# Around the last output projection of an adaLN transformer block: when the Sqrt table is loaded, and where two tiles' residual and LayerNorm are worked out

## The chip, the cores and the metric

The kernel runs on the 8 cores of one Trainium2 chip, as one program with different data on each core. The cores don't talk to each other: each owns 256 of the 2,048 tokens (two tiles of 128, called `t` = 0 and 1) and computes the keys and values that it needs itself. The metric is the time of one execution on the device, in microseconds (us), of the slowest core.

## The reference

One block, all in fp32, with x of shape (1, 2048, 512) and the six modulation vectors of `mod = silu(c) @ wmod`:

```python
h = layernorm(x) * (1 + ca) + sa
x = x + ga * attention(h)           # 30 sliding-window heads, 2 global heads, width 64, RoPE
h = layernorm(x) * (1 + cb) + sb
g, u = h @ w_gate, h @ w_up         # 512 -> 2048
hs = keep_2_of_4_largest(silu(g) * u)
x = x + gb * (hs @ w_down)
```

attention(h) ends in `concat(heads) @ Wo.T + bo`. LayerNorm has no gain of its own, and eps is 1e-5. ga and gb are kept away from zero (at least 0.25 in size).

## The kernel before, in words

**Arithmetic.** Every large matmul is done in three passes of fp32r operands: each operand is split into a high part (a copy, made by ScalarE) and a low part (full minus high, made by GpSimd or VectorE), and hi*hi, hi*lo and lo*hi are summed in one PSUM bank. So each weight tile of 1 MB (a "unit" of 128 x 4 x 512 numbers) is loaded by a DMA of the SyncE queue, copied in two halves by ScalarE (`Weights.high`, L125) and subtracted in two halves by GpSimd (`Weights.low`, L137). For the units of `SHARED` VectorE makes the second low half (`low_beside`, L144).

**Order.** There is no scheduler: each engine's order is written out by hand, and engines wait for one another by semaphores. The weights stream in the order of `STREAM`: ..., O3, g0, u0, g1, u1, d0, g2, u2, d1, g3, u3, d2, d3 (O3 is the last quarter of Wo; g, u and d are the chunks of gate, up and down). The raw ring has two places, so d0 can be loaded once g1's low parts are made. The units from g2 on (`LOADED_LATE`) go to a ring of four that exists only in the FFN block.

**Two blocks.** `stage_attention` and `stage_ffn` are two instruction blocks. At the end of a block all engines meet (the barrier, L416) before the next begins. The attention block ends with the last quarter of the output projection, ("O", 3, t), for the two tiles: each is the sum of four parts of 3 matmuls (L833). Parts 0 and 3 come first, then part 1, then part 2, which needs the last head pair's output (`last_copied`, `last_sums`, `last_high`, `last_low`, L667, L1258, L673, L1264). For tile 0 VectorE then does, in this order: sum times gate into `ps_p[1]` (L1112), plus `x1` (L1271; GpSimd has put x + gate * the other quarters into `x1`, `gated_residual`, L516 and L518), the LayerNorm statistics (L1324, L1326), tile 1's `last_sums` and `last_low`, the reciprocal (L1330) after ScalarE's Sqrt (L752), and the normalized row `yacc` (L1332). TensorE transposes `yacc` (L1002) and only then does tile 1's part 2. VectorE does tile 1's residual, and scales and shifts tile 0's transposed row (L1338); ScalarE and VectorE split it in high and low (L755, L1343), and the block ends.

**Start of the FFN block.** TensorE does the gate chunk g0 of tile 0 (L1497), transposes tile 1's normalized row (`turn_second`, L1478), does u0 of tile 0, and then g0 and u0 of tile 1. VectorE does tile 1's statistics (L1579, L1581), reciprocal (L1583), normalized row (L1585), scale and shift (L1589) and low split (L1592), then u1's second low half (L144, `split(-1)`), and then gate times up of tile 0 (`members`, L1541) and its 2-of-4 choice (`select`: L1553, L1557, L1562, L1566; the magnitudes by ScalarE, L1423). ScalarE does tile 1's Sqrt (L1441), u1's high halves, the Silu of tile 0 (L1415, with a load of the Silu table ahead of it) and then tile 1's high split (L1448). GpSimd makes first low halves: u1, d0, g2, ...

Of the kernel before, what the change touches and what calls it, by code (L numbers as in the profile page):

```python
# [15 lines left out]
F32 = mybir.dt.float32  # L16
F32R = mybir.dt.float32r
BF16 = mybir.dt.bfloat16
ALU = mybir.AluOpType
# [4 lines left out]
P = 128  # L24
# [244 lines left out]
def stage_attention(nc, hold, wmod, x_groups, c_rep, rope, masks, bo_rep, w, modc, ident, own):  # L269


    with ExitStack() as keep:
# [75 lines left out]
        banks = [keep.enter_context(nc.psum_tensor(f"side{i}", [P, 512], F32)) for i in range(3)]  # L348
# [16 lines left out]
        mod_loaded, mod_done = [sem(f"mod_loaded{i}") for i in range(2)], sem("mod_done")  # L365
        z_step, y_step, n_step, n_std, n_turned = sem("z_step"), sem("y_step"), sem("n_step"), sem("n_std"), sem("n_turned")
# [49 lines left out]
        with nc.Block() as block:  # L416
            @block.sync
            def _(sp):
# [29 lines left out]
                for u in STREAM[STREAM.index("V1") + 1:]:  # L448
                    if u in LOADED_LATE:
                        break  # L450
                    w.load(sp, u)
# [3 lines left out]
            def _(pool):  # L455
# [302 lines left out]
            def _(pe):  # L758
# [10 lines left out]
                def side(u, chunks=(0, 1, 2, 3)):  # L769
# [67 lines left out]
                    last.then_inc(side_done, 1)  # L837
# [169 lines left out]
            def _(dve):  # L1007
# [258 lines left out]
                def residual(t):  # L1266

                    side(("O", OCTETS - 1, t))
                    dve.wait_ge(side_read, NUMBER["O", OCTETS - 1, t] + 1)
                    dve.wait_ge(z_step, 2 * t + 2)  # L1270
                    nc.vector.tensor_tensor(x1[:, t, :], ps_p[1][:, :], x1[:, t, :], ALU.add).then_inc(y_step, 1)  # L1271
# [60 lines left out]
                nc.vector.tensor_scalar(yacc[:, 0, :], x1[:, 0, :], mv[:, 0, 0:1], rstd[:, 0:1], ALU.subtract, ALU.mult).then_inc(n_step, 1)  # L1332
                residual(1)
# [10 lines left out]
        return x1, yacc, gates, ffn_hi, ffn_lo, eps  # L1344


def stage_ffn(nc, w, x1, y, gates, modc, hT_hi, hT_lo, eps, ident, out):

    with ExitStack() as ctx:
# [21 lines left out]

        ps_g = [bank(f"ps_g{t}") for t in range(OWN)]
        ps_u = [bank(f"ps_u{t}") for t in range(OWN)]
        ps_d = [bank(f"ps_d{t}") for t in range(OWN)]
# [6 lines left out]
        n_step, n_std, n_turned, n_scaled, n_high, n_low = [sem(f"f_n_{s}") for s in ("step", "std", "turned", "scaled", "high", "low")]  # L1381
        second = slice(P, 2 * P)
# [11 lines left out]
        with nc.Block() as block:  # L1394
            @block.sync
            def _(sp):
                for u in LOADED_LATE:
                    w.load(sp, u)
# [5 lines left out]
            @block.gpsimd  # L1404
            def _(pool):
                for u in SHARED:
                    w.low(pool, u, (0,))

            @block.scalar
            def _(act):  # L1410
# [30 lines left out]
                nc.scalar.activation(std[:, :], mv[:, 1:2], ACT.Sqrt, bias=eps[:, 0:1]).then_inc(n_std, 1)  # L1441
                split(-1)
# [21 lines left out]
            def _(pe):  # L1464
# [16 lines left out]
                def gate_up(n, kind, tiles=range(OWN)):  # L1481
# [3 lines left out]
                    for t in tiles:  # L1485
# [9 lines left out]
                        for a, b in ((hT_hi, hi), (hT_hi, lo), (hT_lo, hi)):  # L1495
                            for c in range(HC):
                                last = nc.tensor.matmul(out_bank[t][:, :], a[:, c, cols], b[:, c, :], start=(k == 0), stop=(k == 3 * HC - 1))  # L1497
                                k += 1
# [208 lines left out]
```

## Time and profile before

| | |
|---|---|
| median of 3 timed runs | 395.52 us (395.09 to 396.17) |
| the profiled execution | 395.55 us |
| span of its slowest core (core 1), first to last instruction | 393.8 us |
| spans of the 8 cores | 391.4 to 393.8 us |
| busy: TensorE 86%, VectorE 75%, ScalarE 59%, GpSimd 40% | of 393.8 us |
| the attention block's last VectorE instruction ends | 307.51 us |
| first matmul of the FFN block | 307.84 us |

The profile is one execution, and its rows are core 1's. PE is TensorE's matmuls, DVE is VectorE, ACT ScalarE, POOL GpSimd. Times of rows count from the span's start. A row of the timeline with "x4" joins four instructions in a row; a bracket behind it tells how long the engine was idle before it and who ended that.

### The profile page before, as it was taken

To read this page: it belongs to the slowest core of one execution; us is meant where nothing else is said; L and a number is where in the kernel's file an instruction comes from. 1 tells how busy PE (TensorE), PEld (TensorE's weight loads), DVE (VectorE), ACT (ScalarE), POOL (GpSimd) and SP (SyncE) were. 2 spreads that over 40 slices of the span, in tenths; PEclk is the share of its full clock that TensorE was granted. 3 is DMA by queue.
4 is the path that set the end of the run, shared out by engine and by line. 5 is a ranking of instruction groups with operands and counts; after the bars stand their busy time and mean duration, and the time that the engine had idled before them with its cause. 6 is when DMAs were issued, how large, how long until landed. Compare 5 with 4: busy or idle time off the path is not lost. (4 is left out here: it accounts for less than half of the span.)

```text
span 393.8 us, 5983 instructions; the slowest of 8 cores (391.4 to 393.8 us)
## 1 busy us (share of the span) xinstructions
PE 340.5 (86%) x1943; PEld 281.5 (71%) x1943; DVE 295.4 (75%) x747; ACT 230.9 (59%) x466; POOL 158.9 (40%) x95
## 2 busy tenths in 40 slices
PE   0338879889999999999999999999894798989996
PEld 0237767669678978888888888888783576778784
DVE  2796674753567679878997899978874489898974
ACT  3464755551577937688678768898762436363410
POOL 0054252631006622747264626565865224252200
PEclk9959997969999999999999999999997598988999
DMA  8997180200003075181108133524304580502001
GB/s 179 290 336 280 35 282 9 98 8 2 1 2 103 5 248 181 37 251 42 49 0 247 48 110 107 161 71 156 115 36 172 201 268 0 199 17 106 0 2 53
DMA packets 12127, 44.36 MB, mean 113 GB/s; under 512 B 1088, under 2 KB 4160, under 8 KB 8640
## 3 DMA queue, kind: packets, MB, share of 16 engines
q1 hardware_dynamic: 10944, 39.78, 30.8%
q10 hardware_dynamic: 1152, 4.19, 3.7%
q8 instruction: 16, 0.26, 0.3%
q14 instruction: 15, 0.12, 0.1%
HBM read 43.45 MB, written 0.52 MB: 112 GB/s over the span
## 5 line engine op out<-in xcount | busy, mean ns | idle before, releaser
L137 POOL TENSOR_TENSOR w_lo<-w_raw,w_hi 128x1024 fp32r<-128x1024 f32 (+1 forms) x39 | 89.0, 2300 | 75.5 <-ACT w_hi L125 75.5
L764 PE MATMUL side<-w_hi,hT_hi 128*128 128x512 f32 (+3 forms) x152 | 42.4, 403 | 8.1 <-DVE hT_lo L1118 7.0
L688 ACT ACTIVATE prob<-prob,negmax 128x256 f32<-128x256 f32 (+1 forms) x60 | 33.4, 560 | 15.5 <-DVE negmax L1215 15.5
L125 ACT ACTIVATE w_hi<-w_raw 128x1024 fp32r<-128x1024 f32 (+1 forms) x40 | 38.8, 1009 | 2.6 <-DMA w_raw<-wq 2.6
L764 PE MATMUL side<-w_lo,hT_hi 128*128 128x512 f32 (+3 forms) x152 | 39.1, 382 | 0.0
L764 PE MATMUL side<-w_hi,hT_lo 128*128 128x512 f32 (+3 forms) x152 | 38.3, 375 | 0.0
L1215 DVE CUSTOM_DVE_ANT_0 prob<-ps_s,mask_sb 128x256 f32<-128x256 f32 (+1 forms) x60 | 26.9, 486 | 12.0 <-PE ps_s L906 12.0
L764 PEld LDWEIGHTS side<-w_hi,hT_hi 128*128 128x128 f32 x152 | 26.4, 203 | 12.6 <-DVE hT_lo L1118 7.2
L782 PE MATMUL side<-ident,xg 128*128 128x128 f32 x64 | 13.3, 335 | 24.5 <-ACT xg L541 14.7
L764 PEld LDWEIGHTS side<-w_lo,hT_hi 128*128 128x128 f32 x152 | 28.7, 201 | 4.7
L647 ACT ACTIVATE pt_hi<-ps_p 128x512 fp32r<-128x512 f32 (+2 forms) x44 | 21.4, 523 | 17.9 <-PE ps_p L926 17.9
L764 PEld LDWEIGHTS side<-w_hi,hT_lo 128*128 128x128 f32 x152 | 28.4, 199 | 4.8
L479 POOL TENSOR_TENSOR k_tok<-rope_parts 128x512 f32<-128x512 f32 (+1 forms) x12 | 14.7, 1222 | 42.0 <-DVE rope_parts L1040 42.0
L782 PEld LDWEIGHTS side<-ident,xg 128*128 128x128 f32 x64 | 8.9, 166 | 27.8 <-issue 13.1
L137 POOL TENSOR_TENSOR w_lo<-w_late_raw,w_hi 128x1024 fp32r<-128x1024 f32 x6 | 15.6, 2594 | 26.1 <-ACT w_hi L125 26.1
L1220 DVE TENSOR_TENSOR pt_lo<-ps_p,pt_hi 128x512 fp32r<-128x512 f32 (+2 forms) x44 | 24.9, 593 | 0.4 <-ACT pt_hi L647 0.4
L1037 DVE TENSOR_TENSOR rope_parts<-side,rope_sb 128x512 f32<-128x512 f32 (+2 forms) x29 | 16.7, 577 | 7.5 <-PE side L764 7.5
L926 PE MATMUL ps_p<-ident,prob 128*128 128x128 f32 x150 | 21.3, 272 | 0.7 <-DVE prob L1234 0.7
L957 PE MATMUL ps_o<-pt_hi,v_tok 128*128 128x256 f32 (+1 forms) x84 | 20.5, 284 | 1.3 <-DVE pt_lo L1220 1.3
L957 PE MATMUL ps_o<-pt_lo,v_tok 128*128 128x256 f32 (+1 forms) x84 | 20.0, 279 | 0.0
L926 PEld LDWEIGHTS ps_p<-ident,prob 128*128 128x128 f32 x150 | 17.6, 140 | 2.7 <-issue 1.1
L1497 PE MATMUL ps_u<-w_hi,v_tok 128*128 128x512 f32 x64 | 18.4, 416 | 0.0
(212 smaller groups left out, 915.8 us busy)
## 6 DMA issues: line engine op xcount, KB each, us to landing
xg<-x_groups SPq DMA_DIRECT2D x16, 256.0 KB, 8.1
w_raw<-wo SPq DMA_DIRECT2D x4, 1024.0 KB, 5.8
w_raw<-wq SPq DMA_DIRECT2D x3, 1024.0 KB, 10.0
w_raw<-wk SPq DMA_DIRECT2D x3, 1024.0 KB, 10.5
w_raw<-wv SPq DMA_DIRECT2D x3, 1024.0 KB, 5.9
w_late_raw<-wd SPq DMA_DIRECT2D x3, 1024.0 KB, 8.2
w_mod<-wmod SPq DMA_DIRECT2D x4, 512.0 KB, 11.4
rope_sb<-wmod ACTq DMA_DIRECT2D x4, 512.0 KB, 6.3
```

The source lines that it names most:

```text
L125: self.nc.scalar.activation(self.parts(u)[0][:, part, 0:n], raw[:, part, 0:n], ACT.Copy).then_inc(self.hi_done, 1)
L137: self.nc.gpsimd.tensor_tensor(self.parts(u)[1][:, part, 0:n], self.raw_place(u)[0][:, part, 0:n], f32(self.parts(u)[0][:, part, 0:n]), AL ...
L647: nc.scalar.activation(hi, src, ACT.Copy).then_inc(pt_high, 1)
L688: nc.scalar.activation(row, row, ACT.Exp, bias=negmax[:, c:c + 1], scale=-1.0, accum_out=den[:, c:c + 1]).then_inc(exped, 1)
L764: last = nc.tensor.matmul(out, left[a][:, c, left_cols], right[b][:, c, right_cols], start=(k == 0), stop=(k == 3 * n_chunks - 1))
L782: last = nc.tensor.transpose(out[:, i * P:(i + 1) * P], xg_tile(k, i)[:, c * P:(c + 1) * P], ident[:, :])
L926: last = nc.tensor.transpose(out[:, b * P:(b + 1) * P], prob[:, hd, block * P:(block + 1) * P], ident[:, :])
L957: last = nc.tensor.matmul(ps_o[:, out + q0:out + OWN * P], v_tok[o % 2][:, t, 2 * (j % 4) + hd, :], pt[:, p0:p0 + OWN * P - q0], start=(n ...
L1037: nc.vector.tensor_tensor(t1, src, cos, ALU.mult)
L1215: nc.vector.tensor_tensor_reduce(row, src, mask[:, m0:m1], NEG_SCALE, 3e38, ALU.add, ALU.min, negmax[:, c:c + 1]).then_inc(row_max, 1)
L1220: nc.vector.tensor_tensor(lo, src, f32(hi), ALU.subtract).then_inc(pt_low, 1)
L1497: last = nc.tensor.matmul(out_bank[t][:, :], a[:, c, cols], b[:, c, :], start=(k == 0), stop=(k == 3 * HC - 1))
```

## The change

In words, by engine:

- **ScalarE**, attention block: after the last weight split it does a Sqrt of `eps` into an unused column, then tile 0's real Sqrt, and only then `last_copied(1)` and `last_high(1)`. New: it copies tile 0's finished residual from `ps_p[1]` to `x1`. FFN block: new copy of tile 1's residual from PSUM to `x1`, after the Sqrt and before u1's high halves.
- **VectorE**, attention block: tile 0's residual stays in `ps_p[1]`, and statistics and normalized row are read from there; the whole norm comes before `last_sums(1)`. Tile 1's residual is gone from this block; it stands at the head of the FFN block, in place in tile 1's PSUM bank (`last_sums`), which is kept over the barrier and is afterwards the down projection's first bank.
- **TensorE**, FFN block: `turn_second` goes between the 4th and the 5th matmul of u0 of tile 0 rather than ahead of it. The first down projection also waits for the copy of tile 1's residual.
- **GpSimd**: tile 1's `gated_residual` comes ahead of g1's first low half; g1's second low half moves to the head of the FFN block, and the first low half of u1 waits for tile 1's low split (L1592).
- **SyncE**: d0's load (it needs g1's low parts) moves to the head of the FFN block's queue, ahead of g2, u2, d1 and g3.

```diff
@@ attention: SyncE, GpSimd
-                    if u in LOADED_LATE:
+                    if u == "d0":
                         break
...
-                (name, h, _), (other, last_h, _) = PAIR_SPLITS[PAIRS]
-                w.low(pool, name, (h,))
                 gated_residual(1)
-                w.low(pool, other, (last_h,))
-                for u in AFTER:
-                    side(u)
+                w.low(pool, "g1", (0,))
@@ attention: ScalarE
                 w.high(act, other, (side_done, NUMBER[last_u] + 1), (last_h,))
+                act.wait_ge(eps_ready, 1)
+                nc.scalar.activation(std[:, 1:2], eps[:, 0:1], ACT.Sqrt)
+                act.wait_ge(n_step, 2)
+                nc.scalar.activation(std[:, 0:1], mv[:, 0, 1:2], ACT.Sqrt, bias=eps[:, 0:1]).then_inc(n_std, 1)
                 last_copied(1)
                 last_high(1)
-                act.wait_ge(eps_ready, 1)
-                act.wait_ge(n_step, 2)
-                nc.scalar.activation(std[:, 0:1], mv[:, 0, 1:2], ACT.Sqrt, bias=eps[:, 0:1]).then_inc(n_std, 1)
+                act.wait_ge(n_step, 3)
+                nc.scalar.activation(x1[:, 0, :], ps_p[1][:, :], ACT.Copy)
@@ attention: TensorE
-                    last.then_inc(side_done, 1)
+                    last.then_inc(last_sum_done if u == AFTER[-1] else side_done, 1)
@@ attention: VectorE (first_residual is the old residual(0) with its sum left in PSUM)
-                residual(0)
+                first_residual()
                 dve.wait_ge(y_step, 1)
-                nc.vector.bn_stats(stats[:, 0, :], x1[:, 0, :]).then_inc(n_step, 1)
+                nc.vector.bn_stats(stats[:, 0, :], ps_p[1][:, :]).then_inc(n_step, 1)
                 dve.wait_ge(n_step, 1)
                 nc.vector.bn_aggr(mv[:, 0, :], stats[:, 0, :]).then_inc(n_step, 1)
-                last_sums(1)
-                last_low(1)
                 dve.wait_ge(n_std, 1)
                 nc.vector.reciprocal(rstd[:, 0:1], std[:, 0:1]).then_inc(rstd_done, 1)
                 dve.wait_ge(rstd_done, 2 * GROUPS + 1)
-                nc.vector.tensor_scalar(yacc[:, 0, :], x1[:, 0, :], mv[:, 0, 0:1], rstd[:, 0:1], ALU.subtract, ALU.mult).then_inc(n_step, 1)
-                residual(1)
+                nc.vector.tensor_scalar(yacc[:, 0, :], ps_p[1][:, :], mv[:, 0, 0:1], rstd[:, 0:1], ALU.subtract, ALU.mult).then_inc(n_step, 1)
+                last_sums(1)
+                last_low(1)
@@ FFN: SyncE, GpSimd, ScalarE
+                w.load(sp, "d0")
                 for u in LOADED_LATE:
...
+                w.low(pool, "g1", (1,))
+                pool.wait_ge(n_low, 1)
                 for u in SHARED:
                     w.low(pool, u, (0,))
...
+                act.wait_ge(n_step, 3)
+                nc.scalar.activation(x1[:, 1, :], ps_d[0][:, :], ACT.Copy).then_inc(x_copied, 1)
                 split(-1)
@@ FFN: TensorE
                 gate_up(0, "g", (0,))
-                turn_second()
-                gate_up(0, "u", (0,))
+                gate_up(0, "u", (0,), turn_second)      # called before its 5th matmul
@@ FFN: VectorE
-                nc.vector.bn_stats(stats[:, :], x1[:, 1, :]).then_inc(n_step, 1)
+                dve.wait_ge(last_sum_done, 1)
+                nc.vector.tensor_tensor(ps_d[0][:, :], ps_d[0][:, :], gates[:, 0, :], ALU.mult).then_inc(z_done, 1)
+                dve.wait_ge(z_done, 1)
+                nc.vector.tensor_tensor(ps_d[0][:, :], ps_d[0][:, :], x1[:, 1, :], ALU.add).then_inc(x_done, 1)
+                dve.wait_ge(x_done, 1)
+                nc.vector.bn_stats(stats[:, :], ps_d[0][:, :]).then_inc(n_step, 1)
...
-                nc.vector.tensor_scalar(y[:, 1, :], x1[:, 1, :], mv[:, 0:1], rstd[:, 0:1], ALU.subtract, ALU.mult).then_inc(n_step, 1)
+                nc.vector.tensor_scalar(y[:, 1, :], ps_d[0][:, :], mv[:, 0:1], rstd[:, 0:1], ALU.subtract, ALU.mult).then_inc(n_step, 1)
```

## Rows read from the trace of the kernel before

**Rows 1.** The page: busy time, share of the span and instructions by engine

```profile
PE 340.5 (86%) x1943; PEld 281.5 (71%) x1943; DVE 295.4 (75%) x747; ACT 230.9 (59%) x466; POOL 158.9 (40%) x95
```

**Rows 2.** The chain that ended last, in time: start us, us, what

```profile
307.84 5.46 PE ps_g L1497 x12
...
313.88 1.38 DVE f_h L1589 x4
...
315.29 0.64 ACT v_tok L1448
...
315.95 0.69 DVE v_tok L1592
...
321.65 2.31 DVE f_rank L1562
```

**Rows 3.** Timeline of VectorE ahead of the barrier: start us, us, instruction

```profile
293.97 0.70 DVE L1112 TENSOR_TENSOR ps_p<-side,gates 128x512 f32<-128x512 f32 x1
...
296.17 0.18 DVE L1326 BATCH_NORM_AGGREGATE mv<-stats 128x2 f32<-128x6 f32 x1
297.06 0.63 DVE L1258 TENSOR_TENSOR ps_o<-ps_s,both 64x128 f32<-64x128 f32 x2 [0.71 <-ACT both L667]
298.04 0.29 DVE L1264 TENSOR_TENSOR aT_lo<-ps_o,aT_hi 128x128 fp32r<-128x128 f32 x1 [0.34 <-ACT aT_hi L673]
...
299.84 1.58 DVE L1332 TENSOR_SCALAR yacc<-x,mv,rstd 128x512 f32<-128x512 f32 x1
303.91 0.70 DVE L1112 TENSOR_TENSOR ps_p<-side,gates 128x512 f32<-128x512 f32 x1 [2.49 <-PE side L833]
...
305.25 1.36 DVE L1338 TENSOR_SCALAR rope_parts<-ps_p,modc 128x128 f32<-128x128 f32 x4
...
307.09 0.42 DVE L1343 TENSOR_TENSOR v_tok<-rope_parts,v_tok 128x256 fp32r<-128x256 f32 x1 [0.15 <-ACT v_tok L755]
```

**Rows 4.** Timelines of ScalarE and GpSimd ahead of the barrier

```profile
293.03 1.07 ACT L125 ACTIVATE w_hi<-w_raw 128x1024 fp32r<-128x1024 f32 x1
...
298.02 1.28 ACT L752 ACT_TABLE_LOAD   x1
...
289.14 7.12 POOL L137 TENSOR_TENSOR w_lo<-w_raw,w_hi 128x1024 fp32r<-128x1024 f32 x3 [3.80 <-ACT w_hi L125]
...
298.80 2.34 POOL L137 TENSOR_TENSOR w_lo<-w_raw,w_hi 128x1024 fp32r<-128x1024 f32 x1
```

**Rows 5.** Timeline of TensorE's matmuls ahead of the barrier

```profile
296.97 0.40 PE L833 MATMUL side<-w_hi,aT_lo 128*128 128x512 f32 x1
301.47 1.11 PE L1002 MATMUL ps_p<-ident,yacc 128*128 128x128 f32 x4 [4.11 <-DVE yacc L1332]
```

**Rows 6.** Timeline of the FFN block's start, all engines

```profile
308.99 1.99 ACT L125 ACTIVATE w_hi<-w_raw 128x1024 fp32r<-128x1024 f32 x2
...
309.31 0.55 DVE L1585 TENSOR_SCALAR yacc<-x,f_mv,f_rstd 128x512 f32<-128x512 f32 x1
...
310.10 2.37 POOL L137 TENSOR_TENSOR w_lo<-w_raw,w_hi 128x1024 fp32r<-128x1024 f32 x1 [8.97 <-ACT w_hi L125]
...
310.99 1.28 ACT L1415 ACT_TABLE_LOAD   x1
...
316.56 1.22 DVE L144 TENSOR_TENSOR w_lo<-w_raw,w_hi 128x1024 fp32r<-128x1024 f32 x1
...
319.08 1.10 DVE L1553 TENSOR_TENSOR f_ge<-f_mag 128x384 bf16<-128x384 f32 x3 [0.70 <-ACT f_mag L1423]
...
321.49 2.38 POOL L137 TENSOR_TENSOR hT_lo<-w_raw,hT_hi 128x1024 fp32r<-128x1024 f32 x1 [9.01 <-ACT hT_hi L125]
```

**Rows 7.** DMA issues from 300 us on, and all late loads: us to landing

```profile
w_late_raw<-wd SPq DMA_DIRECT2D x1, 1024.0 KB, 12.8
...
DMA to landing us min/median/max: 6.4/8.2/16.1
```

**Rows 8.** Windows: us, busy us by engine, granted clock, DMA share, GB/s

```profile
307.80:313.00 5.20, 5.16 (x12) 4.04 (x13) 1.59 (x4) 3.47 (x4) 2.37 (x1) 0.50 0.58 199
```

More of the change, by code:

```diff
@@ L346, in stage_attention @@
         ffn_hi, ffn_lo = [ffn_parts[:, i * HC * OWN * P:(i + 1) * HC * OWN * P].rearrange("p (c n) -> p c n", c=HC) for i in range(2)]
-        banks = [keep.enter_context(nc.psum_tensor(f"side{i}", [P, 512], F32)) for i in range(3)]
+        banks = [(hold if i == NUMBER[AFTER[-1]] % 3 else keep).enter_context(nc.psum_tensor(f"side{i}", [P, 512], F32)) for i in range(3)]
+        last_sums = banks[NUMBER[AFTER[-1]] % len(banks)]
         ps_s = [keep.enter_context(nc.psum_tensor(f"ps_s{i}", [P, 512], F32)) for i in range(2)]
@@ L1264, in last_low, with first_residual @@
                     nc.vector.tensor_tensor(lo, full, f32(hi), ALU.subtract).then_inc(a_low, 1)
[L1266 to L1271, printed above, removed]
+                def first_residual():
+                    side(("O", OCTETS - 1, 0))
+                    dve.wait_ge(side_read, NUMBER["O", OCTETS - 1, 0] + 1)
+                    dve.wait_ge(z_step, 2)
+                    nc.vector.tensor_tensor(ps_p[1][:, :], ps_p[1][:, :], x1[:, 0, :], ALU.add).then_inc(y_step, 1)
                 for j in range(LAST):
@@ L1343, in _, with stage_ffn @@
                     nc.vector.tensor_tensor(ffn_lo[:, part, 0:P], n_full[:, part, :], f32(ffn_hi[:, part, 0:P]), ALU.subtract).then_inc(n_step, 1)
-        return x1, yacc, gates, ffn_hi, ffn_lo, eps
-def stage_ffn(nc, w, x1, y, gates, modc, hT_hi, hT_lo, eps, ident, out):
+        return x1, yacc, gates, ffn_hi, ffn_lo, eps, last_sums, last_sum_done
+def stage_ffn(nc, w, x1, y, gates, modc, hT_hi, hT_lo, eps, last_sums, last_sum_done, ident, out):
     with ExitStack() as ctx:
@@ L1370, in bank @@
             return ctx.enter_context(nc.psum_tensor(name, [P, 512], F32))
+        ps_d = [last_sums, bank("ps_d1")]
         ps_g = [bank(f"ps_g{t}") for t in range(OWN)]
         ps_u = [bank(f"ps_u{t}") for t in range(OWN)]
-        ps_d = [bank(f"ps_d{t}") for t in range(OWN)]
         ps_t = [bank(f"ps_t{t}") for t in range(OWN)]
@@ L1381, in stage_ffn @@
         n_step, n_std, n_turned, n_scaled, n_high, n_low = [sem(f"f_n_{s}") for s in ("step", "std", "turned", "scaled", "high", "low")]
+        z_done, x_done, x_copied = sem("f_z_done"), sem("f_x_done"), sem("f_x_copied")
         second = slice(P, 2 * P)
@@ L1479, in turn_second, with gate_up @@
                     last.then_inc(n_turned, 1)
-                def gate_up(n, kind, tiles=range(OWN)):
+                TURN_SECOND_AT = 4
+                def gate_up(n, kind, tiles=range(OWN), between=None):
                     name = f"{kind}{n}"
@@ L1496, in gate_up @@
                             for c in range(HC):
+                                if between and k == TURN_SECOND_AT:
+                                    between()
                                 last = nc.tensor.matmul(out_bank[t][:, :], a[:, c, cols], b[:, c, :], start=(k == 0), stop=(k == 3 * HC - 1))
@@ L1507, in down @@
                     hi, lo = w.parts(name)
+                    if n == 0:
+                        pe.wait_ge(x_copied, 1)
                     for t in range(OWN):
@@ L1636, in block_program @@
         modc = sb("modc", [P, 6 * HC])
-        x1, yacc, gates, ffn_hi, ffn_lo, eps = stage_attention(nc, ctx, wmod, x_groups, c_rep, rope, masks, bo_rep, w, modc, ident, own)
-        stage_ffn(nc, w, x1, yacc, gates, modc, ffn_hi, ffn_lo, eps, ident, out)
+        x1, yacc, gates, ffn_hi, ffn_lo, eps, last_sums, last_sum_done = stage_attention(nc, ctx, wmod, x_groups, c_rep, rope, masks, bo_rep, w, modc, ident, own)
+        stage_ffn(nc, w, x1, yacc, gates, modc, ffn_hi, ffn_lo, eps, last_sums, last_sum_done, ident, out)
 def rope_tables():
```

1 line of the change is left out of this document (added).

## The prediction, on record before the changed kernel ran

> **What bounds the kernel now.** I read the page first: TensorE is busy for 86% of the span and VectorE for 75% [rows 1], so neither is the bound everywhere, and the change must be read from its own stage. Then the chain that ended last. From the first FFN matmul at 307.84 it runs through TensorE's g0 (5.46 us, twelve matmuls), tile 1's scale and shift, ScalarE's high split, VectorE's low split, and then through the 2-of-4 choice on VectorE, with single instructions of 2.31 us where their neighbours take about 0.24 [rows 2]. Third, the timelines on both sides of the barrier. Look there for who is late: TensorE ends its last free matmul at 297.37 and does nothing until 301.47, because the transposes wait for tile 0's normalized row [rows 5]; that row waits for a Sqrt whose table load begins only at 298.02 [rows 4], and then takes 1.58 us itself [rows 3]. Behind the transposes stands tile 1's part 2, whose operand has been ready since 298.33 [rows 3]. Everything is on one chain that closes the block at 307.51 [rows 3].
>
> **Part 1, up to the barrier.** Start from what doesn't move: tile 0's gate product starts at 293.97 and its statistics end at 296.35 [rows 3]. In-place sums in PSUM cost what the row to SBUF costs; I take the stretch of 2.38 us unchanged. The early Sqrt: ScalarE's last split ends at 294.10, the table load takes 1.28 and the dummy about 0.30, so it is over by 295.7, in time that ScalarE spent waiting until 296.64. This edit costs nothing as long as 0.7 us of cover is left. The real Sqrt and the reciprocal take 0.57 from the end of the statistics to the start of the normalized row (0.04 + 0.30 + 0.02 + 0.17 + 0.04, the same instructions as now without the load): 296.92.
>
> The normalized row now reads PSUM. No row shows a 128x512 tensor-scalar from PSUM. Below it lies 0.55 (from SBUF, GpSimd idle [rows 6]), above it 1.58 (from SBUF, with GpSimd's low split running until 301.14 [rows 3, 4]). Nearest is the scale and shift, same operation from PSUM, 0.40 for 128 columns (four starting 0.32 apart make 1.36 [rows 3]); 384 more columns cost 0.41 (0.70 at 512 against 0.29 at 128 [rows 3]). I take 0.80: it ends at 297.72. A stall behind GpSimd is in the upper bound alone, because the rows of product and sum with a PSUM input show none while GpSimd works (0.70 at 293.97, under its three low splits [rows 3, 4]).
>
> VectorE then does `last_sums(1)` and `last_low(1)`. From the start of the one to the end of the other they take 1.27 now (297.06 to 298.33 [rows 3]); they start 0.08 before the normalized row ends, so they end at 298.91. TensorE's transposes (0.62 at full clock) run beside them, and its part 2 of tile 1 (three matmuls, about 0.95) ends near 299.9, off the chain. Tile 1's product and sum (1.4 us at 303.91) are gone from this block. From the start of L1338 to the end of the last L1343 is 2.26 (305.25 to 307.51 [rows 3]): 298.83 + 2.26 = 301.09. GpSimd has the same work as it had by 298.80 and is done then [rows 4]. The barrier takes 0.33 as now: the FFN block begins at 301.42 rather than 307.84. **Gain 6.42 us**; with the two ends of the tensor-scalar 6.67 and 5.64.
>
> **Part 2, from the barrier to tile 1's low split.** Let S be the block's start. Now the low split ends at 316.64, S + 8.80 [rows 2]. After: product, sum and statistics 2.38, Sqrt and reciprocal 0.57, normalized row 0.80: S + 3.75 (now S + 2.02). Behind it on ScalarE are the copy of the residual (starts S + 3.78; 0.60, the next instruction 0.10 before its end), u1's two high halves and the Silu table (from 308.99 to 312.27, 3.28 together [rows 6]), so to S + 7.56, the Silu 0.60, and only then the high split. It starts at S + 8.08 and takes 0.63, the low split 0.69 more: S + 9.43. ScalarE's queue has become the late one. **Loss 0.63.** The move of the transposes into u0 costs nothing here: at full clock TensorE is there at S + 3.8, and even with g0's 5.46 us at half clock [rows 2] plus four matmuls (1 us) and the transposes (0.7), scale and shift (1.38 [rows 2]) end at S + 8.6, 0.5 late. If also u0's first four run at half clock, it is S + 10.75, a loss of 1.95: that is the upper bound. TensorE's pauses ahead of S shrink from 4.1 [rows 5] and 4 us to at most 1.6, so the half clock of the stage [rows 8] may partly go; that gives nothing, since ScalarE is later.
>
> **Part 3, GpSimd's u1 half.** Now it lies at 310.10 to 312.47, while VectorE idles [rows 6]. After, it is released when the low split ends, together with VectorE's own half of u1 (L144, which starts 0.08 before the low split's end). I expect VectorE first, because its instruction is already queued, then GpSimd for 2.37, until 3.5 us behind the low split. The first comparison of the choice (L1553, two SBUF inputs) starts 2.44 behind it (319.08 against 316.64 [rows 2, 6]). What such a meeting does is in the rows: a rank step that needs some 0.24 took 2.31, from 321.65 to 323.96, under a GpSimd subtraction of 321.49 to 323.87 [rows 2, 6]. So the comparison ends 0.9 late. The next GpSimd piece (d0, 4.85 behind the low split) comes as now, since ScalarE and TensorE trigger it; now three of the four last rank steps are done ahead of it, after the change four steps more are left behind it, 0.26 each. **Loss 1.03.** Bounds: 0 (no meeting) and 2.6 (GpSimd goes first and VectorE's 1.22 us half waits it out). The Trainium skill's page "SBUF — State Buffer" (Who interferes with whom) speaks against this move: it says that GpSimd and a VectorE instruction with two SBUF inputs share a port pair, held for the whole instruction, and that who is issued first decides who blocks. By it the sum is -4.76 if VectorE is first and -3.2 if GpSimd is; the trace agrees with the blocking, in the 2.31 us row. Later stages are triggered by VectorE itself and move with it.
>
> SyncE: d0's load waits for g1's second half (S + 2.35), is issued near S + 2.45, first in the queue. Late loads need 6.4 to 16.1 us [rows 7]; the last two of the four landed 12.8 and 16.1 after their issue, so one behind the other, and the first in line should need about 6.4: S + 8.9. Its high half is wanted at about S + 13, after tile 1's Silu. g2 and the rest come about 5.5 us later than now, the first wanted at S + 19. Hidden, with 4 us of cover for d0. The wait of the down projection for the copy is met 30 us ahead.
>
> **Sum.** -6.42 + 0.63 + 1.03 = **-4.76 us** against the profiled execution's 395.55, and it stands 0.03 from the median of the runs: **390.8 us**. Own range: best -6.67 + 0.63 = -6.0 (389.5), worst -5.64 + 1.95 + 1.03 = -2.7 (392.9).
>
> **Rivals.**
>
> *A. The meeting on the port doesn't happen or costs nothing.* For: rows of GpSimd are rough, and L144 might come second without harm. Against: rows 2. -5.8: 389.7. If a later meeting also falls away (2.1 us), 387.6.
>
> *B. More is given back in the choice.* GpSimd goes first (2.6 for 1.03), or TensorE, idle from about S + 6.3 to S + 9.5, restarts at half clock, which delays the piece of d0 and then VectorE's half of d0. For: a pause of 4 us left it at half clock for the next 5.2 us [rows 5, 8]. Against: VectorE has some 2 us of slack there. -3.2: 392.3.
>
> *C. A table load costs more than its row.* The early load would then end late. In the trace the Sqrt follows its 1.28 us load directly, so I give this little. At 0.7 us later at the first place and 1.38 at the Silu, -4.76 + 2.08 = -2.7: 392.9. The page "ScalarE: Activation LUTs" of the Trainium skill (What ACT_TABLE_LOAD costs) puts a switch at about 2.66 us, load and drain; that is 1.38 more than the row here, and the trace doesn't agree.
>
> *D. d0 comes late: slower.* If the five loads share the engines rather than go in order, d0 lands with the last: the 16.1 us of four [rows 7] and some 3.3 for a fifth (16.1 less 12.8 [rows 7]), 19.4 in all. Two high halves and the low half beside GpSimd's put tile 1's product at landing + 5.3, and in the forecast it ends at S + 20.4 (low split + 11.0). So each microsecond of transfer above 12.6 is lost. 19.4 gives +6.8 - 4.8 = +2.0: 397.6. It gets slower than before by 0.3% above 18.5 us. Against: the landings in order.
>
> *E. The gain is eaten by a resource outside this stage* (a longer spell of reduced clock on the slowest core, the loads 5 us later): within 0.3%, about 395.
>
> **How the numbers follow.** Forecast 0.60, A 0.15, B 0.15, C 0.02, D 0.04, E 0.04. About 0.3% (1.2 us) is what a measurement of this kernel can tell from no change. Faster by more: 0.60 + 0.15 + 0.15 + 0.02 = 0.92; within: 0.04; slower: 0.04. The range reaches from A, a little beyond its first figure, to the worst of the forecast and B: 388.8 to 393.1; outside lie D, E and the lucky tail of A.
>
> **What would show it.** Right: no table load between the statistics and the Sqrt; L1332's successor at about 0.8 us; TensorE's gap of 4.1 us gone; first FFN matmul near 301.4; the high split of tile 1 starting as the Silu ends, near S + 8.1; a comparison of over 1 us just behind `members`. Wrong: a first FFN matmul later than 302.5 (part 1), the high split waiting for TensorE (part 2), L144 at over 3 us (B), a wait for d0's DMA (D). What would make the whole wrong is a chain behind the barrier that doesn't start at tile 1's norm.

## The result, and the profile after the change

The changed kernel took 392.29 us (median of 4 runs, 391.80 to 392.58), the kernel before 395.85 us on the same chip (4 runs, 395.09 to 396.75): ratio 0.9898, with a 95% interval of 0.9871 to 0.9926. It is faster by 1.0%, about 4 us by the ratio and 3.6 by the medians. The forecast was 390.8 (4.76 us less), the range 388.8 to 393.1. Timed a second time on another chip (`changed_again`, below) the ratio was 0.9880, 0.9854 to 0.9907. The forecast is a ratio of 0.988, so neither timing contradicts it. The traces show more: one step is missing from the sum. (Some executions of either kernel, with a lower granted clock on the cores of a die, are longer by several per cent; ratios leave them out, medians don't, so the two differ a little.)

The profiled execution took 392.33 us. The busy line of its page answers to [rows 1]:

```profile
PE 339.8 (87%) x1943; PEld 280.5 (72%) x1943; DVE 294.3 (75%) x747; ACT 231.9 (59%) x469; POOL 159.2 (41%) x95
```

Nothing to see in it: three more instructions of ScalarE, the same shares. The spans of the cores, with the mean granted clock of TensorE (before: 391.4 to 393.8 us):

```profile
core 1: 385.9 us, clock 0.970
...
core 3: 390.4 us, clock 0.965
```

They are now 4.5 us apart, and most of that lies in front of the change: tile 0's gate product starts anywhere from 289.8 to 298.7 us over the cores of the runs below. So I compare cores from that instruction on (the *anchor*, 293.97 in [rows 3]), and in the FFN block from S, its first matmul. Timeline of VectorE ahead of the barrier, changed kernel, core 3, as in [rows 3]:

```profile
293.55 0.70 DVE L1113 TENSOR_TENSOR ps_p<-side,gates 128x512 f32<-128x512 f32 x1
...
295.75 0.18 DVE L1327 BATCH_NORM_AGGREGATE mv<-stats 128x2 f32<-128x6 f32 x1
296.29 0.16 DVE L1329 RECIPROCAL rstd<-std 128x1 f32<-128x1 f32 x1 [0.36 <-ACT std L749]
296.49 0.81 DVE L1331 TENSOR_SCALAR yacc<-ps_p,mv,rstd 128x512 f32<-128x512 f32 x1
297.33 0.63 DVE L1259 TENSOR_TENSOR ps_o<-ps_s,both 64x128 f32<-64x128 f32 x2
298.31 0.29 DVE L1265 TENSOR_TENSOR aT_lo<-ps_o,aT_hi 128x128 fp32r<-128x128 f32 x1 [0.35 <-ACT aT_hi L671]
298.51 1.36 DVE L1338 TENSOR_SCALAR rope_parts<-ps_p,modc 128x128 f32<-128x128 f32 x4
...
301.11 0.70 DVE L1591 TENSOR_TENSOR side<-side,gates 128x512 f32<-128x512 f32 x1 [0.33 <-PEq L418]
```

VectorE goes from the statistics to the scale and shift with two pauses, 0.36 and 0.35. The normalized row from PSUM takes 0.81 (forecast 0.80), and it runs beside a low split of GpSimd without slowing, where 1.58 stood before. The timelines of ScalarE and GpSimd, as in [rows 4]:

```profile
293.69 1.28 ACT L747 ACT_TABLE_LOAD   x1
294.99 0.20 ACT L747 ACTIVATE std<-eps 128x1 f32<-128x1 f32 x1
295.96 0.29 ACT L749 ACTIVATE std<-mv,eps 128x1 f32<-128x1 f32 x1 [0.78 <-DVE mv L1327]
...
296.03 2.36 POOL L137 TENSOR_TENSOR w_lo<-w_raw,w_hi 128x1024 fp32r<-128x1024 f32 x1
301.09 2.38 POOL L137 TENSOR_TENSOR w_lo<-w_raw,w_hi 128x1024 fp32r<-128x1024 f32 x1 [2.71 <-POOLq L418]
310.62 3.30 POOL L137 TENSOR_TENSOR w_lo<-w_raw,w_hi 128x1024 fp32r<-128x1024 f32 x1 [7.14 <-DVE v_tok L1608]
```

The load and the dummy Sqrt are over 0.78 us before the real Sqrt is wanted. The last row is u1's half, of which more below. TensorE's matmuls, as in [rows 5]: the transposes follow part 1 after 0.41 us instead of 4.11. The third and fourth row are in the FFN block: L1477 transposes what the 2-of-4 choice kept of chunk 0, tile 0 and then tile 1; behind them comes the up product u1 of tile 1:

```profile
296.54 0.40 PE L834 MATMUL side<-w_hi,aT_lo 128*128 128x512 f32 x1
297.35 0.66 PE L1003 MATMUL ps_p<-ident,yacc 128*128 128x128 f32 x4 [0.41 <-DVE yacc L1331]
...
326.64 0.69 PE L1477 MATMUL ps_t<-ident,f_h 128*128 128x128 f32 x4
330.24 1.11 PE L1477 MATMUL ps_t<-ident,f_h 128*128 128x128 f32 x4 [2.90 <-DVE f_h L1577]
331.00 2.06 PE L1507 MATMUL ps_u<-w_hi,v_tok 128*128 128x512 f32 x4
```

The chain that ended last, as in [rows 2]:

```profile
305.50 1.89 ACT w_hi L125 x2
307.41 1.28 ACT L1419
308.70 0.60 ACT f_silu L1419
309.30 0.53 ACT v_tok L1454
...
312.98 1.91 DVE f_ge L1564 x3
...
326.08 2.40 DVE f_rank L1573
...
330.24 1.11 PE ps_t L1477 x4
331.35 5.01 PE ps_u L1507 x12
```

TensorE's g0 is gone from its start: the chain is tile 1's norm on VectorE, then ScalarE's queue, then the choice. And at 330.24 TensorE is on it, with twelve matmuls of 5.01 us. The windows show why (us; busy us of PE, PEld, DVE, ACT, POOL; granted clock, DMA share, GB/s), as in [rows 8]:

```profile
301.11:306.31 5.20, 5.20 (x16) 4.11 (x17) 3.25 (x6) 1.71 (x3) 2.37 (x1) 0.67 0.06 17
306.31:310.61 4.30, 2.59 (x14) 1.81 (x12) 2.12 (x6) 3.48 (x5) 0.00 (x0) 1.00 1.02 352
...
325.11:329.11 4.00, 2.23 (x11) 1.63 (x9) 3.86 (x8) 2.38 (x3) 2.80 (x2) 0.81 0.00 0
329.11:335.91 6.80, 5.67 (x16) 4.61 (x17) 5.10 (x10) 0.60 (x1) 0.00 (x0) 0.50 0.33 99
335.91:390.11 54.20, 48.19 (x218) 38.37 (x216) 43.83 (x80) 18.76 (x24) 12.97 (x5) 1.00 0.15 56
```

From 329.11 to 335.91 the clock granted is 0.50, the level of 1.2 GHz; it fell in the pause of 2.90 ahead of tile 1's transposes, which I call the **turn**. Last, the DMA issues, as in [rows 7] (KB, us to landing):

```profile
w_raw<-wd SPq DMA_DIRECT2D x1, 1024.0 KB, 6.7
```

The table below is read from the timelines of all 8 cores of the two profiled executions. "Second product, chunk n" is where `members` of tile 1 (gate times up) ends.

| us | before | changed | forecast |
|---|---|---|---|
| anchor to S | 13.84 to 13.87, one core 13.43 | 7.56 to 7.58 | 7.45 |
| S to tile 1's low split's end | 8.4 to 8.8 | 9.43 to 9.44 | 9.43 |
| first comparison of the choice | 0.56 | 1.35 to 1.38 | 1.5 |
| S to second product, chunk 0 | 18.4 to 18.8 | 20.2 to 20.8 | 20.4 |
| S to second product, chunk 1 | 31.85 to 32.14; 33.0 to 33.3 on three cores | 34.14 to 34.19 on two cores; 35.4 to 36.0 on six | moves with the one above |
| S to the end, mean | 85.9 | 88.7 | 87.6 |
| anchor to the end, mean | 99.7 | 96.3 | 94.9 |

### The profile page after: what moved, and what is told of

It is laid out like the page before. It is cut to its first block and busy times, and to the rows that moved or that the text cites. A ratio compares the mean times of both kernels' runs of the same rounds, so it can differ in the third digit from the quotient of the medians.

```text
span 390.3 us, 5985 instructions; the slowest of 8 cores (385.9 to 390.4 us)
## 1 busy us (share of the span) xinstructions
PE 337.1 (86%) x1943; PEld 278.3 (71%) x1943; DVE 295.0 (76%) x747; ACT 231.6 (59%) x469; POOL 159.8 (41%) x95
## 5 line engine op out<-in xcount | busy, mean ns | idle before, releaser
L137 POOL TENSOR_TENSOR w_lo<-w_raw,w_hi 128x1024 fp32r<-128x1024 f32 (+1 forms) x39 | 90.1, 2327 | 75.7 <-ACT w_hi L125 65.9
L783 PEld LDWEIGHTS side<-ident,xg 128*128 128x128 f32 x64 | 8.5, 161 | 27.3 <-issue 13.8
L1507 PE MATMUL ps_u<-w_hi,v_tok 128*128 128x512 f32 x64 | 19.2, 431 | 0.0
```

The lines of the kernel that those rows point to most:

```text
L137: self.nc.gpsimd.tensor_tensor(self.parts(u)[1][:, part, 0:n], self.raw_place(u)[0][:, part, 0:n], f32(self.parts(u)[0][:, part, 0:n]), AL ...
L783: last = nc.tensor.transpose(out[:, i * P:(i + 1) * P], xg_tile(k, i)[:, c * P:(c + 1) * P], ident[:, :])
```

## The experiments

Eleven kernels ran, in three groups, each group on a chip of its own; a ratio is to the kernel before on the same chip (its medians: 398.19 us for runs 1, 2, 4 and 5; 399.31 for 6, 7, 8 and 11; 397.99 for 3, 9 and 10). A single edit is worth about as much as the interval of a ratio, so what each does is read from its trace. "To the end" is the mean over the 8 cores, from the anchor, in the profiled execution: 99.7 before, 96.3 after.

**1. Is the 0.9 us of the comparison GpSimd's u1 half?** Let it run as early as it can:

```diff
                 w.low(pool, "g1", (1,))
-                pool.wait_ge(n_low, 1)
                 for u in SHARED:
```

> The changed kernel, but GpSimd's first low half of u1 doesn't wait for tile 1's low split. Theory (port): the half then lies at about S + 6.5 to S + 8.9, ahead of VectorE's own half of u1 and of the first comparison; the comparison takes 0.56 us rather than 1.36, tile 1's product (members, second instruction) ends at S + 19.3 to 19.8 rather than S + 20.3 to 20.8, and TensorE's pause ahead of its 2-of-4 transposes shrinks by as much. Time: 1.0 us less than the changed kernel, 391.3. Rival (the comparison's length has another cause, or the piece of d0 then stalls VectorE anyway): the comparison stays at 1.36, or the product at S + 20.3, and the time at 392.3.

Ratio 0.9881 (0.9838 to 0.9924). Timeline of its GpSimd, core 1, from S = 299.25:

```profile
304.66 2.36 POOL L137 TENSOR_TENSOR w_lo<-w_raw,w_hi 128x1024 fp32r<-128x1024 f32 x1 [3.02 <-ACT w_hi L125]
```

The half runs while VectorE idles, and the first comparison takes 0.56 on all cores. Chunk 0's second product ends at S + 19.5 on four cores, 0.8 sooner. On the other four TensorE ran at half clock from S + 8.3 to S + 15.2, and it ended at S + 20.8: nothing won. To the end 95.7, with the clock lost at the turn on all eight. The meeting is shown and costs 0.8; whole, the edit gains less than these runs resolve.

**2. Is it the clock that delays chunk 1?** Twelve matmuls fill the pause at the turn, on operands that are there, into a bank that the transposes overwrite:

```diff
+                if kind == "u" and n == 1 and t == OWN - 1:
+                    for k in range(12):
+                        nc.tensor.matmul(ps_t[0][:, :], hT_hi[:, k % HC, 0:P], hi[:, k % HC, :], start=True, stop=True)
                 if kind == "u" and n > 0 and t == (OWN - 1 if n == 1 else 0):
                     turn(n - 1)
```

> The changed kernel with twelve extra 128x512 matmuls on TensorE (their result is overwritten), while it waits for the 2-of-4 choice of chunk 0 (about S + 24 to S + 29). Theory (clock): the pause of 3.4 to 4.7 us leaves TensorE at half clock for u1 of tile 1 and the down projection's start, which makes chunk 1's second product end at S + 36.0 rather than S + 34.2; with the pause filled, the granted clock there stays at 0.8 or 1.0 on all cores, the product ends at S + 34.2, and the slowest core gains 1.5 to 1.9 us: 390.6. Rival 1 (the loss of 1.9 has another cause, such as the later loads of g2 and u2): no change, 392.3, with the clock up. Rival 2 (extra matmuls bring the 0.81 spells forward or prolong them): 392 or more.

Ratio 0.9876 (0.9835 to 0.9916). Windows of core 5 (S = 300.19), S to S + 23 and the 12 us over the turn:

```profile
300.19:323.19 23.00, 19.74 (x87) 15.80 (x88) 17.24 (x34) 11.04 (x15) 9.21 (x4) 1.00 0.68 229
323.19:335.19 12.00, 9.66 (x47) 7.84 (x46) 10.70 (x19) 5.19 (x8) 3.73 (x2) 1.00 0.32 111
```

Chunk 1's second product ends at S + 33.6 to 34.2 on all eight cores (changed: up to 36.0). Of the cores whose second product of chunk 0 ends alike, at S + 20.24, it is 33.6 here and 36.0 there: the half clock was worth up to 2.4 us. Six cores end at S + 87.0 to 87.5. But cores 2 and 3 were granted 0.8125 from S + 14 for 75 us and ended at S + 90.6. To the end 95.6. The trace shows the term; the timing of the slowest core doesn't show a gain from it.

**3. The same in the kernel before.** The same diff, put into the kernel before.

> The kernel before with the twelve filling matmuls in TensorE's pause ahead of the 2-of-4 transposes of chunk 0. In its first profile five of eight cores kept their clock over this pause and three lost it for 3.4 us, which cost those 0.9 to 1.2 us. Theory (the change lengthened the pause and so made the loss general): the edit gains less here than on the changed kernel, 0 to 1 us in the mean of the cores, with the second product of chunk 1 at S + 32.1 on every core. Rival (the fill itself helps any version alike): 1.5 to 2 us as on the changed kernel.

Ratio 0.9955 (0.9928 to 0.9981). Clock 1.0 from S + 5.6 to S + 83 on all cores, chunk 1's second product at S + 31.8 to 32.2, to the end 99.2: 0.5 less. The timed gain, 0.8 to 2.9 us, is more than that, and the rival's 1.5 to 2 us lies in it. So the kernel before, too, seems to lose at the turn in most executions, and its one profiled execution, where five cores kept the clock, flattered it.

Runs 2 and 3 together, though on two chips, compare the two kernels without a loss at the turn: the six cores of run 2 that weren't at 0.8125 take 94.7 from the anchor to the end in the mean, the eight of run 3 take 99.2. That is -4.5 us for the forecast -4.76, with -6.3 up to S and +1.8 behind it.

**4. Tile 1's residual back in the attention block,** still in PSUM, ahead of the scale and shift:

```diff
@@ stage_attention, behind last_low(1)
+                dve.wait_ge(last_sum_done, 1)
+                nc.vector.tensor_tensor(sum_bank[:, :], sum_bank[:, :], gates[:, 0, :], ALU.mult).then_inc(y_step, 1)
...
+                nc.vector.tensor_tensor(sum_bank[:, :], sum_bank[:, :], x1[:, 1, :], ALU.add).then_inc(y_step, 1)
@@ stage_ffn
-                nc.vector.tensor_tensor(ps_d[0][:, :], ps_d[0][:, :], gates[:, 0, :], ALU.mult).then_inc(z_done, 1)
...
-                nc.vector.tensor_tensor(ps_d[0][:, :], ps_d[0][:, :], x1[:, 1, :], ALU.add).then_inc(x_done, 1)
```

> The changed kernel with product and sum of tile 1's residual put back ahead of the barrier (still in PSUM). Theory: VectorE starts them when TensorE's last part ends (about 0.9 us later than it starts scale and shift now) and they take 1.44, so the FFN block begins 2.4 us later; behind the barrier ScalarE's copy is released 1.44 earlier and tile 1's low split ends at S + 8.0 if TensorE is at full clock from S on, up to S + 9.9 if at half clock: 1.0 to 2.9 us slower than the changed kernel, 393.3 at full clock. Rival (the move of tile 1 behind the barrier is what gives the gain): 4 us slower, as the kernel before. Rival (the barrier's place doesn't matter, the low split ends at the same time): 392.3.

Ratio 0.9963 (0.9933 to 0.9993). Its VectorE, core 5:

```profile
302.25 0.29 DVE L1266 TENSOR_TENSOR aT_lo<-ps_o,aT_hi 128x128 fp32r<-128x128 f32 x1 [0.34 <-ACT aT_hi L672]
303.66 0.70 DVE L1336 TENSOR_TENSOR side<-side,gates 128x512 f32<-128x512 f32 x1 [1.12 <-PE side L835]
```

Anchor to S is 10.24 (changed 7.56): 2.68 for two instructions of 0.70 and the wait of 1.12 for part 2. So of the 6.3 us, 3.6 come from tile 0's side and 2.7 from this move. The low split of tile 1 does not come earlier for it (S + 9.2 to 9.8): g0 is at half clock and takes its 5.0 to 5.5 us again. To the end 98.2, 1.9 more than changed.

**5. Does ScalarE's queue set tile 1's low split?** The copy of tile 1's residual goes behind its high split:

```diff
-                act.wait_ge(n_step, 3)
-                nc.scalar.activation(x1[:, 1, :], ps_d[0][:, :], ACT.Copy).then_inc(x_copied, 1)
                 split(-1)
...
                             nc.scalar.activation(hT_hi[:, :, second], n_full, ACT.Copy).then_inc(n_high, 1)
+                            nc.scalar.activation(x1[:, 1, :], ps_d[0][:, :], ACT.Copy).then_inc(x_copied, 1)
```

> The changed kernel with ScalarE's copy of tile 1's residual moved behind tile 1's high split, so that u1's high halves don't wait for the normalized row. Theory (ScalarE's queue is late): Sqrt ends at S + 2.7, u1's halves at 4.7, Silu table 6.0, Silu 6.6 where TensorE is at full clock; the high split then waits for scale and shift (S + 5.8 at full clock, S + 7.4 on cores at half clock just behind S), and the low split ends at S + 7.9 to 8.8 rather than S + 9.43 on every core. 0.6 to 1.5 us less than the changed kernel, 391.3, unless the longer pause of TensorE at the 2-of-4 transposes takes part of it. Rival (the split waits for TensorE's transposes): low split still at S + 9.4, 392.3.

Ratio 0.9852 (0.9808 to 0.9896). ScalarE, core 0 (S = 301.08):

```profile
305.70 1.28 ACT L1419 ACT_TABLE_LOAD   x1
307.00 0.60 ACT L1419 ACTIVATE f_silu<-ps_g 128x512 f32<-128x512 f32 x1
307.49 0.62 ACT L1452 ACTIVATE v_tok<-f_h 128x512 fp32r<-128x512 f32 x1
308.01 0.59 ACT L1453 ACTIVATE x<-side 128x512 f32<-128x512 f32 x1
```

The low split ends at S + 7.76 on six cores, 1.67 sooner, and at S + 8.74 on the two where TensorE had half clock from S + 0.8 to S + 4.2. To the end 94.6, 1.7 less than changed: in the traces the whole of it is kept, but the ratio doesn't tell this kernel from the changed one. At the turn all eight cores still lost the clock; the windows of core 0, S to the fall and the half clock itself:

```profile
301.08:326.60 25.52, 20.71 (x92) 16.39 (x92) 21.40 (x38) 14.08 (x19) 12.88 (x5) 1.00 0.64 206
326.60:333.40 6.80, 5.00 (x14) 4.13 (x15) 5.67 (x13) 0.60 (x1) 0.00 (x0) 0.50 0.25 80
```

**6. The changed kernel again,** on the chip of runs 7, 8 and 11, for comparison.

> The changed kernel itself, unchanged, on the chip of the other runs of this call, as their yardstick. From tile 0's gate product to the last instruction it took 94.9 to 96.8 us on the eight cores of its first profile (96.3 in the mean), the kernel before 99.0 to 100.7 (99.7). Expected: the same mean within 0.5 us, and 3 to 5 us less than the kernel before in time.

394.30 us, ratio 0.9880 (0.9854 to 0.9907). Anchor to S 7.56 to 7.57 and low split S + 9.43 everywhere. Chunk 1's second product at S + 34.5 to 36.6; four cores were granted 0.8125 from S + 37 to S + 40 on, for over 50 us, and ended at S + 91.0 to 92.6, the others at S + 89.3 to 89.8. To the end 98.3, where I had expected 96.3 within 0.5. Two profiled executions of one kernel, alike to 0.02 us up to tile 1's low split, lie 2 us apart at the end.

**7. The early table load alone,** in the kernel before:

```diff
@@ kernel before, ScalarE
+                act.wait_ge(eps_ready, 1)
+                nc.scalar.activation(std[:, 1:2], eps[:, 0:1], ACT.Sqrt)
                 last_copied(1)
                 last_high(1)
-                act.wait_ge(eps_ready, 1)
                 act.wait_ge(n_step, 2)
```

> The kernel before with one edit: the dummy Sqrt ahead of tile 1's copy, so that the table is loaded early. Theory (port): the real Sqrt then ends at about 298.3 by the old profile's times, and the normalized row starts 1.3 us earlier but still ends when GpSimd's subtraction does, with 2.9 us for 1.6; FFN start unchanged, time as before (within 0.3 us). Rival (the table load is what holds the chain): 1.3 us faster than before.

This theory of mine fell. Ratio 0.9935 (0.9906 to 0.9964), anchor to S 11.08 on average: 2.7 less, where I had expected next to nothing. Timeline of VectorE, core 6, and of GpSimd below it:

```profile
298.16 0.29 DVE L1265 TENSOR_TENSOR aT_lo<-ps_o,aT_hi 128x128 fp32r<-128x128 f32 x1 [0.34 <-ACT aT_hi L673]
298.37 0.15 DVE L1331 RECIPROCAL rstd<-std 128x1 f32<-128x1 f32 x1
298.56 0.70 DVE L1333 TENSOR_SCALAR yacc<-x,mv,rstd 128x512 f32<-128x512 f32 x1
...
298.94 2.54 POOL L137 TENSOR_TENSOR w_lo<-w_raw,w_hi 128x1024 fp32r<-128x1024 f32 x1
```

The normalized row starts at 298.56, and GpSimd's last low split only at 298.94: VectorE is in first, takes 0.70, and GpSimd takes a little longer (2.54 for 2.34). Without the early load it started at 299.84 [rows 3], under the split that began at 298.80 [rows 4], and took 1.58. Counted from the anchor the row starts 1.4 sooner and takes 0.9 less, 2.3 in all; the other 0.4 lies behind it, in TensorE's transposes and tile 1's part 2. The load's own 1.3 us decides who gets in first. The timed gain is 2.6 us (1.4 to 3.7). The trace doesn't show it at the end (100.6): at the turn all eight cores got half clock for 6.8 us, and six were granted 0.8125 from about S + 36 on and ended at S + 90.1 to 90.7, the two others at S + 86.9 and 87.2.

**8. The same, and GpSimd's last split moved** to the FFN block with d0's load behind it, as in the change. If the stall counted apart from the load, this had to gain more.

```diff
@@ the diff above, and (SyncE's loads of the attention block now stop at d0)
-                w.low(pool, other, (last_h,))
@@ FFN block, GpSimd
+                w.low(pool, "g1", (1,))
@@ FFN block, SyncE
+                w.load(sp, "d0")
```

> The kernel before with the early table load and g1's second low half (with d0's load behind it) moved past the barrier; the residuals stay as they were, and tile 0's normalized row still reads SBUF. Theory (port): the row now takes 0.55 and ends near 299.1 by the old times, the FFN block begins 2.9 us earlier than before (tile 0's gate product to the barrier's end 10.9 to 11.0 rather than 13.84). Behind the barrier tile 1's row waits for GpSimd (1.0 us), which is hidden behind TensorE's g0 at half clock. 2.5 to 3 us faster than before. Rival: no more than the 1.3 us of the table.

Ratio 0.9934 (0.9908 to 0.9960), anchor to S 11.29, where I had expected 10.9 to 11.0. It gains no more than the run before: with the load early, GpSimd's split costs nothing where it stood. (The row took 0.63 to 0.70, not the expected 0.55: it ran beside GpSimd's sum into `x1`. Six cores were again at 0.8125 for the last part; to the end 100.2.)

**9. The early load left out of the changed kernel** (only its line with the Sqrt of `eps` is gone).

> The changed kernel without the dummy Sqrt, so that the table is loaded when tile 0's real Sqrt comes, after the statistics. Theory: everything from there to the barrier is 1.28 to 1.3 us later, tile 0's gate product to the barrier's end 8.85 us rather than 7.57, and the time 1.3 us more than changed. Rival (the load hides behind tile 1's last part, as GpSimd or TensorE bind the block): less than 0.5 us.

Ratio 0.9920 (0.9896 to 0.9944). Its ScalarE, core 7:

```profile
297.90 1.28 ACT L748 ACT_TABLE_LOAD   x1 [2.33 <-DVE mv L1326]
299.20 0.30 ACT L748 ACTIVATE std<-mv,eps 128x1 f32<-128x1 f32 x1
```

Anchor to S 8.90 to 8.92, 1.34 more than changed, and 1.2 more to the end (97.5). In the new order the load costs its row and no more.

**10. Tile 1's transposes back ahead of u0** (`turn_second()` as a call of its own between g0 and u0).

> The changed kernel with tile 1's transposes back ahead of u0 of tile 0 rather than between its 4th and 5th matmul. Theory (ScalarE's queue is the late one): the low split of tile 1 still ends at S + 9.4 on every core, time as changed. TensorE waits some 0.7 us for the normalized row (S + 3.75) on cores at full clock. Rival (the interleaving is worth its 0.7 to 0.9 us): low split later or earlier by as much.

Ratio 0.9893 (0.9842 to 0.9943). The low split ends at S + 9.43 on all cores, as changed: where the transposes stand is worth nothing, because ScalarE is later.

**11. The edits of runs 1, 5 and 2 together:** early u1 half, copy behind the split, filled turn, in the changed kernel.

> The changed kernel with the three edits together: u1's first low half not held back, the copy of tile 1's residual behind tile 1's high split, twelve filling matmuls in TensorE's pause. Theory (the three losses are separate terms): tile 1's low split ends at S + 7.8 to 8.8, the first comparison takes 0.56 us, the second product of chunk 0 ends at S + 17.8 to 18.8, the second product of chunk 1 near S + 31.1 to 32.1 because TensorE isn't at half clock behind the pause, and the end comes at S + 84.4 to 85.5 on cores without a spell at 0.81: 4 us less than the changed kernel by these cores. Rival (the earlier VectorE only lengthens or moves TensorE's pauses, and each gain is given back by half clock elsewhere): no better than copy_behind_split alone, S + 87.

388.61 us against 394.30 of the changed kernel on that chip: ratio 0.9740 to the kernel before (0.9716 to 0.9764), faster than both. Core 7, from S to the end:

```profile
302.83:387.40 84.57, 74.51 (x336) 59.45 (x336) 70.19 (x130) 33.55 (x44) 25.63 (x10) 0.99 0.30 106
```

Chunk 1's second product at S + 31.2 to 32.2, the end at S + 84.5 to 85.5, to the end 92.8; no half clock on any core between S + 4.2 and S + 82. Taken alone the three gain 0.6, 1.7 and 0.7 to the end in their traces, 2.9 in all; together 3.5 against the changed kernel's first profile, 5.5 against the one of this chip (run 6, where 1.0 of the mean is four cores at 0.8125), and 5.7 by the medians.

## Why the prediction came out as it did

**Up to the barrier: right.** Anchor to S went from 13.8 to 7.57: a gain of 6.2 to 6.3 for a forecast 6.42. The terms were met: load hidden with 0.78 us to spare, 0.56 from the statistics to the normalized row (forecast 0.57), 0.81 for the row from PSUM, the barrier 0.33. The missing 0.11 is `last_sums(1)`, which began 0.03 behind that row and not 0.08 before its end. The sum didn't need to know who stalled whom, as it priced the new order from its own rows; how the 6.3 divides is what runs 4, 7 and 9 added.

**To tile 1's low split: right,** S + 9.43 to the hundredth, and for the reason given: run 5 took ScalarE's copy away and got 1.67 us, run 10 moved TensorE's transposes and got nothing. One remark beside it, that a better clock at the block's start would give nothing, held for the changed kernel only: once the copy is gone, the half clock at S + 0.8 decides between S + 7.76 and S + 8.74.

**GpSimd's u1 half: right in kind.** It was issued at 310.62, while VectorE's half ran from 310.46 to 311.68; its 3.30 us are 2.38 of work and about 0.9 of waiting. The product behind it, with one input in PSUM, took 0.68 as ever. Then came the comparison, with both inputs in SBUF:

```profile
L1564 DVE TENSOR_TENSOR f_ge<-f_mag x3: 277/410/1360, 313.0 to 314.6; 128x384 bf16<-128x384 f32 x1, 128x256 bf16<-128x256 f32 x1, 128x128 bf16<-128x128 f32 x1
```

Started at 312.98, it took 1.36 (the largest of the three numbers, ns) and ended at 314.34, 0.42 after GpSimd's end at 313.92: it waited the split out. Run 1 removed it. The rule of the Trainium skill's page "SBUF — State Buffer" (Who interferes with whom), that who is issued first decides and the other is blocked for the whole instruction, would make VectorE first and the sum -4.76; the trace agrees with it, for both of these waits. The term's size, 1.03 from the low split to chunk 0's second product, came out at 0.8 to 0.9 on five cores and 1.4 on three, 1.06 in the mean; that the mean fits so well is partly luck. GpSimd's piece of d0 was to come 4.85 behind the low split as before. It did on three cores (4.86); on the five whose TensorE had been at half clock at S + 8 or S + 11 it came 6.1 to 7.3 behind, and stalled a later VectorE instruction.

**What failed** is the sentence behind it in part 3, that later stages "are triggered by VectorE itself and move with it". From S + 20.4 to chunk 1's second product that isn't so: between them lie TensorE's transposes and u1 of tile 1, twelve matmuls, which VectorE waits for. At full clock they follow VectorE; from one product to the other it takes 13.4 us, before and changed. At 0.50 it takes 14.6 to 14.8 (3.4 us of half clock) or 15.6 to 15.8 (6.8 us of it), so 1.2 to 2.4 more. In the profiled execution the two cores without half clock there come out at -4.6 and -4.4 against the five such cores of before (99.5), near the forecast although chunk 0 had cost them 0.55 (see B below), and the mean of all is -3.4 (99.7 to 96.3). Run 2 shows the cause: with the pause filled, all cores are back at S + 33.6 to 34.2. I had priced this as rival E, a longer spell of reduced clock on the slowest core, at 4 in 100 and as eating the whole gain; the same mechanism with a price of 1.2 to 2.4 us belonged in the sum as a term of its own. The rows for it were in the kernel before: three of its cores had it.

**Is that loss of the change's making?** Most likely not, though no run shows it whole. The FFN block of run 7 is the old one, and there all eight cores lost the clock, for 6.8 us, in a pause of 4.2 us. In the one profile of the kernel before, all eight cores had been granted 0.8125 from S + 13 to S + 15 on, and the longer that lasted, the shorter TensorE's pause was: 2.6 to 2.9 us on the four cores with 15 us of it, 3.0 to 3.3 on the four with 7 to 8. Three of the eight lost the clock, for 3.4 us. TensorE's pause and its window in run 7 (core 6), then its window and pause in the kernel before (core 1):

```profile
332.47 1.11 PE L1472 MATMUL ps_t<-ident,f_h 128*128 128x128 f32 x4 [4.20 <-DVE f_h L1567]
330.41:337.31 6.90, 4.84 (x14) 3.98 (x15) 5.93 (x13) 0.60 (x1) 0.20 (x1) 0.51 0.20 57
...
321.10:336.30 15.20, 12.59 (x53) 10.34 (x52) 14.16 (x25) 7.38 (x11) 7.15 (x3) 0.81 0.13 56
335.38 0.75 PE L1471 MATMUL ps_t<-ident,f_h 128*128 128x128 f32 x4 [2.61 <-DVE f_h L1566]
```

In every profile but those of runs 2, 3 and 11 and that of the kernel before at least six cores lost it. The mean clocks of the timed executions point the same way: in 15 of the kernel before no core had more than 0.965, and in 10 of run 3 on that chip 34 cores of 80 had 0.971 or 0.972. A mean doesn't say where the clock was lost. If both kernels usually lose at the turn, the term that I left out stands on both sides and cancels, and it is luck that the timed differences (-4.0 and -4.8 us, each to about 1.1) lie nearer the forecast than the profiled pair. What decides for a core and an execution whether the clock falls stays open: the kernel before paused 3.24 us there on core 6 and kept it, 2.79 on core 2 and lost it.

**The rivals.** A (no meeting): excluded by the 1.36. B (GpSimd first, or TensorE restarting at half clock behind its idle time): GpSimd was not first. Its second half did happen: on three cores TensorE was granted 0.50 from S + 8.3 on, in its idle time behind u0, and chunk 0's second product ended at S + 20.8 rather than 20.25. That is 0.55, within its 1.6. C (a load dearer than its row): excluded by run 9 with 1.34, and in the changed kernel the Silu starts 0.01 us behind its load. The Trainium skill's page "ScalarE: Activation LUTs" (What ACT_TABLE_LOAD costs) has about 2.66 us for a switch with its drain; the trace doesn't agree, as the Sqrt of run 9 starts 0.02 us behind a load of 1.28. (The 2.7 us of run 7 are the load and the stall that it led to.) D (d0 late): it landed in 6.7 us, first in line, as the forecast had it (6.4).

## What to carry to other kernels

Price a reordering stage by stage from one fixed instruction, not from the span: the stages up to the choice came out within 0.2 us, while the spans of the cores scattered by several. When the engine that sets the pace hands over to TensorE after a pause, ask what clock it restarts at and carry the price of half clock as a term, with its chance, even where the changed code lies far from it. And once a stall is gone, look at what the queue of the next late engine still does ahead of the needed instruction: one copy moved behind one split was worth 1.7 us here.

## What the runs showed of the hardware that I had not expected

- **A load of 1.3 us can be worth 2.7.** It moved a VectorE instruction to 0.38 us ahead of a GpSimd one instead of 1.04 behind it (run 7), and the stall went too.
- **A tensor-scalar of 128x512 from PSUM** takes 0.81, from SBUF 0.55 [rows 6]; beside GpSimd the first stays at 0.81, the second took 0.70 when it was first and 1.58 when it came second. Reading from PSUM was dearer by 0.26 and immune.
- **The granted clock also stood at 0.8125,** between its two levels, for 50 to 75 us on two or more cores together (cores 2 and 3 in run 2, 2, 3, 6 and 7 in run 6, six cores each in runs 7 and 8). Cores with it over the last part ended 1.2 to 4.7 us later than the others of their run, which is as much as most edits here are worth.
- **Filling TensorE's pause paid.** Twelve discarded matmuls (2.9 us) in a pause kept the clock at 1.0 over the turn on all the cores but the two at 0.8125 (run 2), and on every core of runs 3 and 11. In run 3 the timed gain was 0.8 to 2.9 us; the timing of run 2, whose profile has two cores at 0.8125, shows none against the changed kernel.
